# A graph-attention layer on one core: the first maximum by TensorE, x normalised in place, the u columns ahead of hw, and four unread matmuls

### What is the reference?

```python
h  = max(layernorm(x), 0)                       # x is 4096 x 128, adj is 4096 x 4096, non-negative
hw = h @ W
pos, neg = (adj > 0), (adj < 0)
h_plus, h_minus = pos @ hw, neg @ hw
e_plus  = leaky_relu((h_plus @ a1 + h_minus @ a2)[:, 0], 0.2)
e_minus = leaky_relu((h_minus @ a1 + h_plus @ a2)[:, 0], 0.2)
scores = where(adj > 0, e_plus[None, :], -9e15); scores = where(adj < 0, e_minus[None, :], scores)
x + (softmax(scores, axis=1) * adj) @ hw
```

### What was edited?

- x is loaded into `xn` (the memory of `product_T`) and normalised where it lies; the wait of L385 goes, and slots 6 and 7 are free from the start. `hT` holds all 8 groups, in the memory that `high` uses afterwards.
- ACT normalises groups 0, 2, 4, 5, 7 and POOL 1, 3, 6. PE makes all of u first (only the projections of groups 0 and 1 stand between), then the other six projections; ACT copies u before hw, with the load of the exp table between them.
- The maximum over the partitions is made by PE (`spread_max`): a transpose of `first_max` to one row, DVE's maximum of it, a matmul that spreads it, and DVE's copy to `shift`. The two stages' transposes and four matmuls of 512 columns, whose result nobody reads, stand on PE ahead of it.
- POOL splits u in two halves (`split_u`), the second behind the first G; it no longer runs `partition_all_reduce` there.
- All tables are new.

```diff
+MAX_BANK = 7
-SSSSSSSS SSSSSSLL SLSESSGS SSLPLSLS SLSSSSSS ESSGSSSS PLLSLSLS LPSLSPLL SELSGLSL LSLPLSSP LLSLPLSS
+SSSSSSSS SSSSSSSS ELSGLSLS PLLSLSSS SSSSSSSE SSGLSSSP LLSLSLSL PSLSPLLS LSELSGLS LSPLLSLP SLSPLLSL
-G_BEFORE_CHUNK = (3, 7, 16, 29, 39, 51, 69, 81)
+G_BEFORE_CHUNK = (1, 6, 17, 29, 39, 51, 75, 81)
-        x_sb = slots[:, SLOTS - 2:SLOTS, :].rearrange("p s (t f) -> p (s t) f", f=F)
-                if not before and load.slot >= SLOTS - 2:
-                    for g in range(NG // 2 * (load.slot - SLOTS + 2), NG // 2 * (load.slot - SLOTS + 3)):
-                        sp.wait_ge(xn_ready[g], 1)
-            pool.wait_ge(first_max_ready, 1)
-            nc.gpsimd.partition_all_reduce(shift[:, :], first_max[:, :], P, bass.bass_isa.ReduceOp.max)\
-                .then_inc(shift_ready, 1)
+            split_u(0)
+            make_G(0)
+            split_u(1)
+            with pool.Fori(1, T // QT) as q:
+                make_G(q)
...
-                if first and group.n < 2:
-                    pe.wait_ge(hw_copied, NG)
+                if first and group.n == 1:
+                    pe.wait_ge(scores_ready, 1)
...
+            def spread_max():
+                pe.wait_ge(hw_copied, NG)
+                pe.wait_ge(first_max_ready, 1)
+                nc.tensor.transpose(ps[0:1, MAX_BANK, 0:P], first_max[:, :], ident[:, :]).then_inc(max_turned, 1)
+                pe.wait_ge(max_ready, 1)
+                nc.tensor.matmul(ps[:, MAX_BANK, P:P + 1], ones[0:1, :], max_row[0:1, :], start=True, stop=True)\
+                    .then_inc(max_spread, 1)
             ahead = 0
             for stage in stages:
+                if stage.n == 0:
+                    transpose(stages[0])
+                    transpose(stages[1])
+                    pe.wait_ge(hw_copied, NG)
+                    for _ in range(4):
+                        nc.tensor.matmul(ps[:, MAX_BANK, :], wa_wide[:, :], u_wide[:, 0:QW], start=True, stop=True)
+                    spread_max()
+                    ahead = 2
...
                 if q == 0:
                     nc.vector.reduce_max(first_max[:, :], e_plus[:, :], AX.X).then_inc(first_max_ready, 1)
-                    v.wait_ge(shift_ready, 1)
+                    v.wait_ge(max_turned, 1)
+                    nc.vector.reduce_max(max_row[0:1, :], ps[0:1, MAX_BANK, 0:P], AX.X).then_inc(max_ready, 1)
+                    v.wait_ge(max_spread, 1)
+                    link(nc.vector.tensor_copy(shift[:, :], ps[:, MAX_BANK, P:P + 1]))
```

More of the change, by code:

```diff
@@ L429, in _, with split_u, make_G @@
             pool.wait_ge(const_ready, 2)
[L430 to L443, removed]
-            pool.wait_ge(first_max_ready, 1)
-            nc.gpsimd.partition_all_reduce(shift[:, :], first_max[:, :], P, bass.bass_isa.ReduceOp.max)\
-                .then_inc(shift_ready, 1)
+            def split_u(h):
+                half = slice(h * HALF, (h + 1) * HALF)
+                pool.wait_ge(hw_copied, (h + 1) * NG // 2)
+                rest = uv[:, half, 0]
+                for k in range(3):
+                    part = cols[:, half, U_COLS.start + k]
+                    nc.gpsimd.tensor_tensor(part, rest, ones[:, 0:HALF], ALU.mult).then_inc(u_step, 1)
+                    pool.wait_ge(u_step, 5 * h + 2 * k + 1)
+                    if k < 2:
+                        nc.gpsimd.tensor_tensor(u_rest[:, k, half], rest, part, ALU.subtract).then_inc(u_step, 1)
+                        pool.wait_ge(u_step, 5 * h + 2 * k + 2)
+                        rest = u_rest[:, k, half]
+                nc.gpsimd.tensor_tensor(cols[:, half, U_COLS], cols[:, half, U_COLS],
+                                        units[:, 0:3 * HALF].rearrange("p (k c) -> p k c", c=3), ALU.mult)\
+                    .then_inc(u_ready, 1)
+            split_u(0)
             nc.gpsimd.memset(f_rest[:, :, :], 0.0).then_inc(G_ready, FREE_QUAD)
-            with pool.Fori(0, T // QT) as q:
+            def make_G(q):
                 steps = 5 * q
@@ L597, in widen_u @@
                     pe.wait_ge(u_wide_copied, g - 1)
-                nc.tensor.matmul(ps[:, 2 + g % 2, :], wa_wide[:, :], hT[:, g % HT, :], start=True, stop=True)\
+                nc.tensor.matmul(ps[:, 2 + g % 2, :], wa_wide[:, :], hT[:, g, :], start=True, stop=True)\
                     .then_inc(u_wide_done, 1)
@@ L614, in _ @@
             widen_u(0)
-            for g in range(1, NG):
-                transpose_xn(g)
-                widen_u(g)
-                project(g - 1)
-            project(NG - 1)
+            transpose_xn(1)
+            transpose_xn(2)
+            widen_u(1)
+            transpose_xn(3)
+            widen_u(2)
+            project(0)
+            transpose_xn(4)
+            widen_u(3)
+            project(1)
+            transpose_xn(5)
+            widen_u(4)
+            transpose_xn(6)
+            widen_u(5)
+            transpose_xn(7)
+            widen_u(6)
+            widen_u(7)
+            for g in range(2, NG):
+                project(g)
             pe.wait_ge(u_wide_copied, NG)
@@ L701, in _ @@
             nc.vector.memset(cols[:, :, ONE_COL], MASK_UNIT)
-            def measure(h):
+            for h in range(2):
+                half = slice(h * HALF, (h + 1) * HALF)
                 for g in range(h * HALF // XG, (h + 1) * HALF // XG):
```

90 lines of the change are left out of this document (39 added, 51 removed).

### What did one profiled run look like?

How to read it: one execution, slowest core, us unless ns; L and a number is a source line. 1 busy time by engine, 2 the same in 40 slices (tenths; PEclk the granted TensorE clock), 3 DMA queues, 4 the chain that set the end, 5 groups by cost and what they waited for, 6 DMA issues and landing times.

```text
span 430.6 us, 8006 instructions
## 1 busy us (share of the span) xinstructions
PE 359.5 (83%) x2963; PEld 291.7 (68%) x2963; DVE 301.5 (70%) x605; ACT 298.0 (69%) x353; POOL 49.0 (11%) x90
## 2 busy tenths in 40 slices
PE   0676610923999999999999999999999999999991
PEld 0354510712878887888888888888888888888880
DVE  4834472699789999999867577567665565646574
ACT  1654521331779888888898888889877887887860
POOL 0840321204003004011020001002000000000000
PEclk9998955675999999999999999999999999999996
DMA  8975495277799799996976666766657866840103
GB/s 231 389 263 174 174 358 173 97 229 260 264 346 348 247 294 353 365 304 207 317 230 201 196 199 208 235 208 220 204 157 231 278 201 208 264 135 2 50 0 100
DMA packets 80310, 96.02 MB, mean 223 GB/s; under 512 B 3344, under 2 KB 65936, under 8 KB 80272
## 3 DMA queue, kind: packets, MB, share of 16 engines
q1 hardware_dynamic: 79840, 95.43, 67.9%
q10 hardware_dynamic: 432, 0.07, 0.1%
HBM read 93.39 MB, written 2.10 MB: 222 GB/s over the span
## 4 chain that ended last, share of the span: by engine, by line
PE 48%; issue 40%; ACT 5%; POOL 3%; DVE 2%; DMA 2%; POOLq 0%
PE ps L661 24%; PE ps L644 16%; PE ps L674 3%; PE ps L598 2%; PE ps L608 2%; DMA slots<-in_adj 2%; DVE selected L745 1%; ACT product_T L487 1%; ACT hT L501 1%; POOL G_quad L455 1%; ACT high L562 1%; ACT u_wide L505 1%; POOL cols L436 1%; POOL u_rest L439 0%; ACT hw L511 0%
## 5 line engine op out<-in xcount | busy, mean ns | idle before, releaser
L754 DVE TENSOR_TENSOR low<-ps,high 128x1024 fp32r<-128x1024 f32 x128 | 156.0, 1222 | 77.8 <-ACT high L562 76.2
L562 ACT ACTIVATE high<-ps 128x1024 fp32r<-128x1024 f32 x128 | 130.7, 1021 | 73.1 <-PE ps L644 73.0
L644 PE MATMUL ps<-ident,slots 128*128 128x128 f32 x1024 | 139.1, 281 | 6.3 <-DVE low L754 5.3
L661 PE MATMUL ps<-high,G_high 128*128 128x512 f32 x256 | 112.6, 440 | 32.2 <-DVE G_low L806 32.2
L565 ACT ACTIVATE mask<-high 128x1024 int8<-128x1024 f32 x128 | 135.4, 1057 | 4.1
L644 PEld LDWEIGHTS ps<-ident,slots 128*128 128x128 f32 x1024 | 111.7, 142 | 7.4 <-DVE low L754 5.5
L745 DVE SCALAR_TENSOR_TENSOR selected<-slots,u_wide 128x512 bf16<-128x512 f32 (+1 forms) x112 | 91.3, 857 | 19.6 <-issue 18.9
L661 PE MATMUL ps<-low,G_high 128*128 128x512 f32 x256 | 102.3, 400 | 0.0
L661 PE MATMUL ps<-high,G_low 128*128 128x512 f32 x256 | 101.1, 395 | 0.0
L661 PEld LDWEIGHTS ps<-high,G_high 128*128 128x128 f32 x256 | 49.3, 193 | 38.3 <-issue 32.9
L674 PEld LDWEIGHTS ps<-cols,mask 128*128 128x128 fp8e4 x1024 | 34.0, 96 | 36.0 <-issue 34.4
(11 more groups left out here) (80 smaller groups left out, 146.1 us busy)
## 6 DMA issues: line engine op xcount, KB each, us to landing
slots<-in_adj SPq DMA_DIRECT2D x170, 512.0 KB, 5.3
slots<-in_x SPq DMA_DIRECT2D x4, 512.0 KB, 6.6
x_out<-in_x SPq DMA_DIRECT2D x8, 256.0 KB, 5.8
out<-x_out SPq DMA_DIRECT2D x8, 256.0 KB, 4.5
W_aug<-in_L_gnn_W ACTq DMA_DIRECT2D x1, 64.0 KB, 2.8
a_sb<-in_L_gnn_a ACTq DMA_DIRECT2D x2, 0.5 KB, 4.7
```

The lines of the kernel that those rows point to most:

```text
L562: nc.scalar.activation(high[:, s, :], ps[:, pair:pair + 2, :].rearrange("p b n -> p (b n)"), ACT.Copy).then_inc(first_read, 1)
L644: tr = nc.tensor.transpose(ps[:, pair + j, to:to + P], chunk_block(stage, j, k), ident[:, :])
L661: nc.tensor.matmul(ps[:, product_bank, :], left[:, b, :], right[:, s, at], start=first and j == 0 and m == 0, stop=last and j == CB - 1 an ...
L754: nc.vector.tensor_tensor(low[:, s, :], ps[:, pair:pair + 2, :].rearrange("p b n -> p (b n)"), high[:, s, :].bitcast(FP32), ALU.subtract). ...
```

### How fast was the old version?

| | |
|---|---|
| median of 3 runs | 434.23 us (434.20 to 434.43) |
| profiled execution | 432.47 us, span 430.6 us |
| PE busy | 359.5 us (83%) |
| DVE busy | 301.5 us (70%) |
| ACT busy | 298.0 us (69%) |
| POOL busy | 49.0 us (11%) |
| moved by DMA | 96.02 MB, 223 GB/s over the span |
| mean granted clock of PE | 0.936 |

### Did it help?

Change in run time: -3.9%.

| | before | after |
|---|---|---|
| median | 434.33 us (4 runs, 434.20 to 434.82) | 417.29 us (4 runs, 416.09 to 418.68) |
| ratio | | 0.9607, 95% interval 0.9569 to 0.9645 |
| profiled execution, span | 432.47, 430.6 us | 416.09, 414.3 us |
| PE, DVE, ACT, POOL busy | 359.5, 301.5, 298.0, 49.0 us | 360.3, 305.9, 300.6, 48.9 us |

A forecast was written before the change was run, and what follows sets the result against it. PE was taken to bound the kernel from the fifth stage, whose start hangs on DVE's early steps. Starting it 19.0 us earlier gives span 430.6 - 19.0 = 411.6; adding 1.87 and 1.76 gives 415.2 us, range 411.5 to 420.5.

The forecast's parts named there:

- Bound by PE from the fifth stage, what counts is when it starts: Middle stretch, PE at 2.51 us a stage; fifth stage forecast to start at 84.9 against 103.87, 19.0 us earlier.
- u ahead of hw, 12.3 us: Prologue, with five groups normalised on ACT: last u copied at 37.3 instead of 49.59, 12.3 us earlier.
- The replay: Prologue replayed in program order with durations from the profile before; its own error was put at 2 us.
- The four matmuls cost all they take: PE ahead of the maximum: four unread matmuls take 3.9 us, to 52.6, and delay DVE by all of it.
- The projections at the low clock at first: PE after 2.8 us idle: two projections at 1.7 us, four at 1.0, 7.3 in sum.
- Round trip of the maximum, 2.0 us: PE and DVE turn and spread first_max: 2.0 us, bounds 1.2 and 3.6, putting scores at 54.7.
- G_quad right behind its scores: Row 0: G_quad starts at 55.7, within 1 us of its scores, against 7.3 us behind them before.
- aftermath of the reduction: POOL before row 0's G_quad: 6.3 us of excess gap ascribed to partition_all_reduce, to vanish when it leaves.
- 25.8 us of steps and 1.2 of waiting between the scores: DVE from row 0's to row 1's scores: 25.8 us of work plus 1.2 waiting for PE, scores 1 at 81.7.
- Loads: Supply rival: late loads cost 3 us each where they bind, 416 to 421 us; chance 0.10.
- 4 us before its use: b13, on SP's queue behind a load waiting for PE's sixth stage, was forecast to land 4 us before use.
- The middle moved as a block, and the tail: From the fifth stage on, the stretch and the 9.7 us tail behind the last product move earlier unchanged.

The follow-up runs named there:

- first profile: Profiled execution of the changed kernel in the main result, nothing further changed: 416.09 us, span 414.3 us.
- second profile: Profiled execution of the same changed kernel, timed again beside the follow-up experiments with nothing altered: median 417.33 us (416.49 to 418.31), this execution 418.31.

### Why the prediction held, point by point

**Bound by PE from the fifth stage, what counts is when it starts.** Right. The fifth stage began 21.7 us earlier in the first profile and 18.1 in the second; forecast 19.0.

**u ahead of hw, 12.3 us.** The last u was copied at 36.24 instead of 37.3 in the first profile, and at 38.22 in the second. The replay took the clock's rise where it lay before; it differed between two executions of the same kernel, and moved first_max by 1.9 us. The order of hw and u alone, with the later load of the exp table, is the smaller part of the 12.3: with hw between the groups again the last u was copied at 42.93, against 38.04 in the kernel without the four, so 4.9 us are the order's and some 7 belong to x in place, the fifth group on ACT and the room in `hT`, which no run took apart; the new tables weren't tried alone either. What the order is worth in the time is 5.4 us by the medians and 3.6 between the profiled executions.

**The four matmuls cost all they take.** Right in kind: DVE waited 4.66 us for L699, and without the four the scores came 3.6 us earlier. Forecast 3.9. What the step left out was the end of the program, 3.3 us longer with them in the two profiles; by the medians the four cost 5.8 us in all. They also warmed nothing: with them the clock fell at about 53.9 and the first product at 54.13 ran slow, and without them it fell at about 54.4, when the first product had begun.

**The projections at the low clock at first.** Forecast 7.3. With the gap of 2.85 us ahead of them, two profiles show them at the high clock throughout (5.98 us), four partly at the low one (7.44 three times and 7.57), and two nearly throughout (8.7). One value was forecast where there are several; the one forecast is near the commonest.

**Round trip of the maximum, 2.0 us.** It took 1.25 (49.45 to 50.70), at the lower bound; mis-sized by 0.75.

**G_quad right behind its scores.** Right: 0.55 us (50.70 to 51.25). The aftermath of the reduction belongs to it, as the kernel with POOL's maximum showed.

**25.8 us of steps and 1.2 of waiting between the scores.** 27.37 and 27.49 in all, with P waiting 1.34 and 1.46. Right within 0.5.

**Loads.** No load held DVE or PE's products in these two profiles. But the seventh stage's block was what PE's transposes waited for until 78.03, and ACT's reading of that stage then waited 0.15 us for PE, in the second profile 0.76; the fifth stage waited for G_low all the same. There was no room left here; "4 us before its use" was too good for this one.

**The middle moved as a block, and the tail.** Wrong, and this is the step that failed. "So I move the stretch as a block, and the tail behind the last product (9.7 us) too" took it that code of the same count of stages runs the same. The stage was 0.016 us longer by the place of `high`, which is 1.4 to 1.8 of the 1.8 to 2.0 us that the stretch from the seventh stage on grew by, and the end 3.2 us longer, in step with PE's code. In the first profile a start 2.7 us better than forecast hid half of it: 416.09 against 413.5. That start was luck, not foresight, as the clock rose early and held in the gap; in the second profile it was 0.8 worse than forecast, and the execution took 418.31. So the median came within 2.1 of the forecast partly because errors of opposite sign met; it also lay 1.2 above the profiled execution where 1.76 was forecast.

### What carries over to other kernels?

Work put on an idle engine to keep its clock up is free only where nobody waits for that engine next: the same matmuls cost 5.8 us ahead of the maximum, and seven in four other gaps brought 3.5 net of the longer end. Where the clock survives a gap in one execution and not in another, count with both values, and look at several executions before a few us are explained. After an edit, measure the end of the program and the pitch of the long stretch by themselves: neither is in any list of steps, and here they were 5 us.

### What did the hardware show that was not expected?

- With the same instructions before it, the same kernel's PE ran at the high clock from 21.3 us on in one execution and from 27.2 on in another, and held it behind a gap of 2.85 us in the one and lost it in the other: 3.4 us of the scores of row 0. Spans of one kernel on one chip differ by 1.6 to 4.5 us over six runs; the clock is the likely reason, not shown run by run.
- The end of the program took 2.3 or 5.1 to 5.8 us behind DVE's last instruction, and the time outside the span was 1.8 or 2.8 to 3.4 us, in step with which instructions PE's program holds but for one run of a kernel with two more matmuls, which had 1.9; cutting the four matmuls to one column each left the long end, leaving out waits removed it.
- Exchanging the places of two buffers of equal size, `high` and `low`, changed PE's stage from 2.523 to 2.507 us.
- `partition_all_reduce` with nothing to cover it cost POOL 8.3 us ahead of it and 7.1 behind, where its own row shows 0.38 us. By PE and DVE the same maximum took 1.25 us.
